# Causal attention units in the chunk order 0, 3, 2, 1, with chunk 0 maxima and shifts taken earlier

### What does this kernel compute?

```python
x = x + _L0_attn_ref(_layernorm(x), w_qkv, w_out)       # causal, the part that changes
x = x + _L0_ffn_ref(_layernorm(x), ...)
x = x + _L1_attn_ref(_layernorm(x), ...)                # not causal
x = x + _L1_ffn_ref(_layernorm(x), ...)

scores = jnp.einsum('bhsd,bhtd->bhst', q, k) / sqrt(8)  # in _L0_attn_ref, after rotary embedding
scores = jnp.where(causal, scores, -jnp.inf)
attn = jax.nn.softmax(scores, axis=-1)
out = jnp.einsum('bhst,bhtd->bhsd', attn, v)            # then heads joined, @ w_out.T
```

### What does the change do?

The causal units run in the chunk order 0, 3, 2, 1. A unit of chunk 0 that follows another one of chunk 0 (units 1, 2 and 3) is "early": all its maxima are taken two units ahead, none is urgent, VectorE forms its shift ahead of the other reductions of a segment, and the shift is turned in the second half step of the preceding unit.

```diff
 def unit_order(layer):
-    chunks = range(C) if layer else range(C - 1, -1, -1)
+    chunks = range(C) if layer else (0, 3, 2, 1)
     return [(c, g) for c in chunks for g in range(G)]
...
-    ahead = [len(reductions(n)) * 3 // 8 if n != 1 else 4 for n in range(NU)]
+    early = [causal and n > 0 and units[n][0] == 0 and units[n - 1][0] == 0 for n in range(NU)]
+    ahead = [len(reductions(n)) if early[n] else len(reductions(n)) * 3 // 8 if n != 1 else 4 for n in range(NU)]
...
-    shift_at = [len(halves[n]) - (2 if causal else 3) for n in range(NU)]
+    shift_at = [1 if n + 1 < NU and early[n + 1] else len(halves[n]) - (2 if causal else 3) for n in range(NU)]
     urgent_by = [shift_at[n] - (2 if causal else 1) for n in range(NU)]
...
-            if slot < 2:
+            if slot < 2 and urgent:
                 enough = min(enough, urgent)
...
+                while n + 2 < NU and early[n + 2] and follow:
+                    follow.pop(0)()
                 for i in range(len(todo) + 1):
```

### What does the profiler show before the change?

How to read it: one execution, slowest core, us unless ns; L and a number is a source line. 1 busy time by engine, 2 the same in 40 slices (tenths; PEclk the granted TensorE clock), 3 DMA queues, 4 the chain that set the end, 5 groups by cost and what they waited for, 6 DMA issues and landing times. The chain is left out here.

```text
span 1638.5 us, 30725 instructions
## 1 busy us (share of the span) xinstructions
PE 1458.2 (89%) x11729; PEld 651.8 (40%) x11729; DVE 1167.8 (71%) x1556; ACT 1045.4 (64%) x1992; POOL 226.5 (14%) x310
## 2 busy tenths in 40 slices
PE   6689999999988999686899999999999999983874
PEld 3233334444435444342333333333333333342773
DVE  6889878868535111349999999999999998346223
ACT  2247888888753222222488888888888888851552
POOL 4001112113230000120000000000000000001774
PEclk9579999999978999775699999999999999995998
DMA  4300000000000000120000000000000000004444
GB/s 151 111 1 8 8 8 8 15 8 14 14 2 1 1 0 0 60 71 13 0 8 8 8 8 8 8 8 8 8 8 8 2 1 1 1 1 128 124 143 138
DMA packets 34285, 45.91 MB, mean 28 GB/s; under 512 B 6000, under 2 KB 18749, under 8 KB 33631
## 3 DMA queue, kind: packets, MB, share of 16 engines
q1 hardware_dynamic: 29535, 38.76, 7.7%
q0 software_dynamic: 2496, 4.21, 0.9%
q10 hardware_dynamic: 2112, 1.05, 0.3%
HBM read 36.06 MB, written 8.85 MB: 27 GB/s over the span
## 5 line engine op out<-in xcount | busy, mean ns | idle before, releaser
L639 DVE TENSOR_REDUCE maxp<-banks 128x2 f32<-128x1024 f32 (+1 forms) x800 | 942.0, 1200 | 114.4 <-PE banks L483 64.1
L622 ACT ACTIVATE probs<-banks 128x512 f32<-128x512 f32 x1568 | 841.9, 596 | 167.2 <-PE banks L509 123.7
L528 PE MATMUL banks<-probs,V 128*9 128x256 f32 (+3 forms) x6016 | 482.3, 395 | 3.8 <-POOL probs L586 2.8
L509 PE MATMUL banks<-Q,K 64*128 64x512 f32 (+3 forms) x1664 | 435.2, 480 | 12.6 <-ACT probs L622 9.3
L483 PE MATMUL banks<-K,Q 64*128 64x512 f32 (+3 forms) x1664 | 381.1, 432 | 36.3 <-DVE maxp L639 29.9
L509 PEld LDWEIGHTS banks<-Q,K 64*128 64x128 f32 x1664 | 179.3, 185 | 369.6 <-ACT probs L622 317.2
L483 PEld LDWEIGHTS banks<-K,Q 64*128 64x128 f32 x1664 | 181.0, 198 | 82.6 <-DVE maxp L639 71.0
L528 PEld LDWEIGHTS banks<-probs,V 128*9 128x9 f32 x6016 | 91.3, 88 | 242.3 <-ACT probs L622 184.1
L572 POOL CAST Q<-Q 32x512 fp32r<-32x512 f32 x64 | 38.9, 607 | 703.0 <-ACT Q L610 580.8
L822 PE MATMUL banks<-work,flex 128*128 128x512 f32 x256 | 110.5, 592 | 0.0
L610 ACT ACTIVATE Q<-banks 32x512 fp32r<-32x512 f32 x64 | 37.7, 589 | 89.7 <-PE banks L468 88.6
(11 more groups left out here) (157 smaller groups left out, 914.9 us busy)
## 6 DMA issues: line engine op xcount, KB each, us to landing
ew<-in_down SPq DMA_DIRECT2D x39, 256.0 KB, 2.8
Q<-q_rows SPq DMA_DIRECT2D x256, 32.0 KB
tables<-in_tables SPq DMA_DIRECT2D x2, 2048.0 KB, 8.9
q_rows<-qb SPq DMA_DIRECT2D x8, 512.0 KB, 2.8
up_all<-in_up SPq DMA_DIRECT2D x1, 2064.0 KB, 12.1
flex<-in_h SPq DMA_DIRECT2D x2, 1024.0 KB, 7.1
x<-in_x SPq DMA_DIRECT2D x4, 256.0 KB, 3.9
xn_rows<-xn SPq DMA_DIRECT2D x1, 1024.0 KB, 6.1
```

The source lines that it names most:

```text
L509: mm = pe.matmul(ebank(e)[:, at:at + CW - low], k.K[rows, 2 * g + block, kt * P:(kt + 1) * P], k.Q[rows, n % Q_RING, block, low:CW], start ...
L528: mm = pe.matmul(acc[32 * j:32 * j + HD + 1, low + a:low + z], k.V9[:, kt, g * HG + j, :], k.probs[:, tile, at + a:at + z], start=(s == 0) ...
L622: act.activation(k.probs[:, number % 8, :], ebank(e), ACT.Exp, scale=scale).then_inc(e_done, 1)
L639: dve.tensor_reduce(dst, src, AX.X, ALU.max).then_inc(m_done, 1)
```

### What were the times without the change?

| what | value |
|---|---|
| median of three runs | 1641.64 us (1635.99 to 1641.96) |
| the profiled execution | 1640.22 us, span 1638.5 us |
| TensorE matmuls busy | 1458.2 us, 89% of the span |
| VectorE busy | 1167.8 us, 71% |
| ScalarE busy | 1045.4 us, 64% |
| GpSimd busy | 226.5 us, 14% |
| mean granted TensorE clock | 0.923 of full speed |

### What happened to the run time?

About level: a run takes 0.46% less time than it did.

| | before | changed |
|---|---|---|
| median | 1640.87 us (9 runs, 1635.99 to 1642.79) | 1632.49 us (9 runs, 1627.61 to 1635.39) |
| ratio | | 0.9954, 95% interval 0.9939 to 0.9969 |
| profiled execution, span | 1640.22 us, 1638.5 us | 1634.65 us, 1632.9 us |
| attention, first VectorE instruction to last exponential | 55.29 to 489.72 us: 434.4 us | 52.69 to 485.29 us: 432.6 us |

The account below looks back on a forecast made before the run. It took TensorE to bound the attention's middle, VectorE its new start, and open chains its old end. Terms: 46.4 + 5 - 33 = 18 us, output phase perhaps 1 or 2 more, giving 1622 us, between 1610 and 1634 us.

Parts of the forecast that it names:

- The middle is bound by TensorE, the two ends are not: Causal attention: TensorE busy 49.46 of 50 us in the middle; VectorE alone works at the start, open chains at the end.
- VectorE sets the start: Start of causal attention: VectorE's reductions, small operations and an allowance make 84 us, so chunk 3 starts near 140 us.
- 33 us lost at the start: Start of causal attention: first chunk 3 unit's output copied near 179 us, against 145.8 before, a loss of 33 us.
- the allowance of 7 us for its idle time: Start of causal attention: 7 us allowed for first chains, within the 84 us before the first chunk 3 unit.
- the price itself: First chunk 3 unit: 60 ScalarE instructions, at 81 in 50 us some 37 us, from near 140 to near 179 us.
- Eight reductions fewer, some 5 us: Attention behind the first chunk 3 unit: same order as before, less eight chunk 0 reductions, saving some 5 us.
- 46.4 us removed from the end: End of causal attention: moving the four chunk 0 units to the front removes their 443.3 to 489.7 us, 46.4 us.
- The rival, half clock until 140 us and 1653 us: Attention start: clock 0.50 until 140 us, first chunk 3 unit some 30 us longer, about 1653 us; slower given chance 0.06.
- The output phase may add 1 or 2: Output phase after the attention: entered at full clock instead of 0.78, it may add 1 or 2 us of gain.

### Why was the prediction right in direction and wrong in size?

The main cause of the outcome: the whole gain comes from the early maxima and shifts of the chunk 0 units, and the new chunk order gives half of it or more back. With the early maxima and shifts alone the kernel took 1625.0 us; with the order alone 1645.2 us, against 1640.7 us before; with both 1632.5 us. By the attention's own length in the traces, which scatters far less, the early part alone takes 15.0 us off (434.4 to 419.4 us), the order alone adds 4.1 us, and both together take 1.8 us off. Call "the head" the stretch from the attention's first VectorE instruction to the output copy of the first chunk 3 unit (VectorE's copy of its finished sums). Moved to the front, the chunk 0 units lie where VectorE was already busy 93% of the time; the head grew by 45.9 us, by 30.5 us of VectorE's work and 15.4 us of its idle time. At the end, where these units stood before, early shifts bring the tail from 46.6 to 31.9 us.

- **"The middle is bound by TensorE, the two ends are not": fits the traces.** In the middle TensorE was busy 49.4 to 49.5 of 50 us in both traces.
- **"VectorE sets the start": right in the main.** With half of the columns of 30 reductions left out VectorE had 14.8 us less to do, and the first chunk 3 exponential came 12.1 us sooner; holding the clock alone brought 1.7 us there. For the first 48 us it is not shown: VectorE was idle for 10.0 us of them.
- **"33 us lost at the start": the term that failed.** The prediction set the first chunk 3 unit's output copy 33 us later than before; it came 43.3 us later (189.07 against 145.77 us). VectorE's work up to the first chunk 3 exponential was priced well (24 + 41 reductions and small operations, 77 us; 75.4 us measured), but the allowance of 7 us for its idle time was 16.0 us, so that chunk 3 began at 144.1 instead of 140 us, even though the attention started 2.6 us sooner. Of these 16 us, 10.0 lie in the first 48 us, in the chunk 0 units themselves; TensorE was then busy 87% of the time at a clock of 0.64, and whether that clock is the reason was not tried. Then the first chunk 3 unit took 45.0 us to its copy, not 39. Of these 6 us, 2.8 went with the half clock: its first eight exponentials took 8.8 us, and with the clock held at 1.00 the unit took 42.2 us. The other 3.2 us are the price itself, taken from ScalarE's rate in the middle (37 us, set at 39). Holding the clock at 1.00 from 105 us on shortened the head by 4.5 us, and taking seven maxima out of TensorE's queue ahead of chunk 3 by 4.1 us; the two were not run together.
- **"Eight reductions fewer, some 5 us": mis-sized.** From the first chunk 3 unit's copy to the last chunk 1 exponential the kernel took 296.2 instead of 298.6 us. VectorE was busy 8.3 us less there, but TensorE, busy 97% of that stretch, only 3.6 us less:

```profile
145.77:444.37 298.60, 290.44 (x3051) 123.41 (x3051) 235.05 (x243) 248.81 (x464) 54.19 (x108) 1.00 0.04 11
```

```profile
189.07:485.29 296.22, 286.85 (x2959) 119.65 (x2963) 226.76 (x232) 247.71 (x462) 49.60 (x102) 1.00 0.03 7
```

- **"46.4 us removed from the end": 1 us too much, and not what the order is worth.** The two exponentials at 443.29 us, from which it counts, and one of its four shift copies, at 442.08 us, do not lie in the chunk 0 stretch: the former are the last of chunk 1, and the four chunk 0 units take 45.4 us (444.4 to 489.7). The prediction saw that the chain stood open between these units, and did not ask what closing it in place would bring: 14.7 us, without touching the head.
- **The rival, half clock until 140 us and 1653 us: near on the clock, wrong on the cost.** The clock was full at 80 us, up for a moment at 100 to 110, and at half from 110 to 152 us. But from 110 to 125 us VectorE set the pace: with the clock held at 1.00 there the head was the same within 0.4 us. The first chunk 3 unit lost 2.8 us to its slow start, not 30. What the half clock costs ahead of 100 us no run shows.
- **"The output phase may add 1 or 2": not shown.** What follows the attention took 1.2 us less, and the same program took 1141.9 to 1151.2 us there in the eight traces.

By the prediction's own terms the sum becomes 45.35 + 2.38 - 43.30 = 4.4 us, and 4.4 us is what the traces show at the last exponential (489.72 to 485.29). That the median fell by 8.4 us, 4 us more, is not explained by the attention and stays open.

### What carries over to other kernels?

Work moved out of a latency-bound tail is free only on engines that are idle where it lands: price the moved units by the engine that bounds the new place (here in the main VectorE), not by the one they starved in the old place (here ScalarE). When a change has two parts, one that closes a wait and one that moves the work that waited, ask first what the closing alone is worth; here it was more than the whole. And price each saved piece of work by the engine that bounds its own stretch.

### What did the runs show of the hardware?

- A half-clock TensorE cost nothing while VectorE set the pace, and this changed within one unit: with the clock at 1.00 instead of 0.50 from 110 to 125 us the head moved by 0.4 us; holding it there to 150 us as well brought it to 4.5 us. Score matmuls done three times over, into the same bank, were what held the clock.
- With the order 0, 3, 2, 1 VectorE waited 0.47 us at the entry of the attention in every trace, with the order 3, 2, 1, 0 it waited 2.93 and 2.98 us. That the queries of the first four units are fetched while later chunks are still projected is the likely reason; it was not tried by itself.
